# Cross-attention scores of a decoder layer: 64-row product pairs on two partition halves instead of stacked 128-row products

## The edit

The keys are no longer stacked by high and low. Keys 0 to 511 lie on partitions 0 to 63 and keys 512 to 1023 on partitions 64 to 127, with the high parts in `k_h` and the low parts in `k_l`. A block of scores is six products of 64 rows: high query by high keys, high query by low keys, low query by high keys, each once for either key half, with the two halves issued one after the other. The product of the two low parts is no longer formed. The query tiles and the counts and sizes of the copies and subtractions are as before.

```diff
+KCH = M // 2
...
-        k_st = sx("k_st", [P, B, 2, M], F32R)
+        k_h = sx("k_h", [P, B, 2, KCH], F32R)
+        k_l = sx("k_l", [P, B, 2, KCH], F32R)
...
 def high_k(unit, b, c, heads_=(0, 1), bank=MISC):
-    act.activation(k_st[rows, b, h, c * 512:c * 512 + 512], banks[rows, bank], ACT.Copy)\
+    act.activation(k_h[64 * c:64 * c + 64, b, h], banks[64 * h:64 * h + 64, bank], ACT.Copy)\
...
 def low_k(unit, b, c, heads_=(0, 1), bank=MISC):
-    dve.tensor_tensor(k_st[other, b, h, cols], banks[rows, bank], k_st[rows, b, h, cols].bitcast(F32),
+    dve.tensor_tensor(k_l[keys, b, h], banks[rows, bank], k_h[keys, b, h].bitcast(F32),
...
 def score(head, unit, b, h, q, prologue=False):
-    for c in range(2):
-        dst = banks[:, S_BANK + 2 * (q % 2) + c]
-        keys = k_st[:, b, h, c * 512:(c + 1) * 512]
-        pe.matmul(dst, q_hh[:, b, h, q * P:(q + 1) * P], keys, start=True, stop=False)
-        mm = pe.matmul(dst, q_ll[:, b, h, q * P:(q + 1) * P], keys, start=False, stop=True)
+    cols = slice(q * P, (q + 1) * P)
+    for i, (qs, ks) in enumerate(((q_hh, k_h), (q_hh, k_l), (q_ll, k_h))):
+        for c in range(2):
+            rows = slice(64 * c, 64 * c + 64)
+            mm = pe.matmul(banks[:, S_BANK + 2 * (q % 2) + c], qs[rows, b, h, cols], ks[rows, b, h],
+                           start=(i == 0), stop=(i == 2))
     mm.then_inc(sx_ps, 1)
```

More of the change, by code:

```diff
@@ L743, in high_k @@
                 for h in heads_:
-                    rows = slice(64 * h, 64 * h + 64)
-                    act.activation(k_st[rows, b, h, c * 512:c * 512 + 512], banks[rows, bank], ACT.Copy)\
+                    act.activation(k_h[64 * c:64 * c + 64, b, h], banks[64 * h:64 * h + 64, bank], ACT.Copy)\
                         .then_inc(mh_ok, 1)
@@ L1131, in low_k @@
             def low_k(unit, b, c, heads_=(0, 1), bank=MISC):
-                cols = slice(c * 512, c * 512 + 512)
+                keys = slice(64 * c, 64 * c + 64)
                 for h in heads_:
-                    rows, other = slice(64 * h, 64 * h + 64), slice(64 - 64 * h, P - 64 * h)
+                    rows = slice(64 * h, 64 * h + 64)
                     dve.wait_ge(mh_ok, halves(unit, f"k{c}") + h + 1)
-                    dve.tensor_tensor(k_st[other, b, h, cols], banks[rows, bank], k_st[rows, b, h, cols].bitcast(F32),
+                    dve.tensor_tensor(k_l[keys, b, h], banks[rows, bank], k_h[keys, b, h].bitcast(F32),
                                       ALU.subtract).then_inc(misc_out if h else half_out, 1)
```

## What the kernel has to compute

```python
qh = (q @ Wq).reshape(B, N, 16, 64).transpose(0, 2, 1, 3)
kh = (kv @ Wk).reshape(B, M, 16, 64).transpose(0, 2, 1, 3)
vh = (kv @ Wv).reshape(B, M, 16, 64).transpose(0, 2, 1, 3)
scores = jnp.einsum('bhnd,bhmd->bhnm', qh, kh) * 64 ** (-0.5)
attn = jax.nn.softmax(scores, axis=-1)
out = jnp.einsum('bhnm,bhmd->bhnd', attn, vh)
```

## Where the time went without the edit

| what | value |
|---|---|
| median of three executions | 1015.89 us (1015.83 to 1017.35) |
| span of the profiled execution | 1014.7 us |
| busy in the span | PE 92%, VectorE 68%, ScalarE 61%, GpSimd 34% |
| busy between 300 and 400 us (cross-attention) | PE 98.85, PE weight loads 80.75, VectorE 83.98, ScalarE 89.85 us of 100 |
| granted TensorE clock between 300 and 400 us | 1.00 |

### One profiled run, no edit

The page is one execution under the profiler, slowest core; times in us unless marked ns, Lnnn a source line. Parts: engine busy times, 40 slices in busy tenths (PEclk is TensorE's granted clock), DMA queues, the critical chain, the costliest instruction groups (busy, mean ns, idle before and its releaser), DMA issues.

```text
span 1014.7 us, 16469 instructions
## 1 busy us (share of the span) xinstructions
PE 928.7 (92%) x4996; PEld 740.5 (73%) x4996; DVE 688.5 (68%) x1022; ACT 617.7 (61%) x1156; POOL 342.5 (34%) x423
## 2 busy tenths in 40 slices
PE   2489897699999999999999999897899999999997
PEld 2357686488787778788787778596677777777775
DVE  6446555788888888888888888555655555555554
ACT  1466655598899898898899898744222222222222
POOL 5133334052232424242232422163244433433440
PEclk9779998799999999999999999899999999999999
DMA  4000000000000000000000000201011111111111
GB/s 146 0 1 1 1 0 0 1 16 17 1 16 0 16 0 16 0 0 16 0 0 0 0 0 1 60 6 32 32 47 47 47 44 35 46 47 47 47 31 42
DMA packets 10778, 21.62 MB, mean 21 GB/s; under 512 B 2465, under 2 KB 5153, under 8 KB 10530
## 3 DMA queue, kind: packets, MB, share of 16 engines
q1 hardware_dynamic: 10754, 21.32, 6.7%
HBM read 20.27 MB, written 1.05 MB: 21 GB/s over the span
## 4 chain that ended last, share of the span: by engine, by line
PE 62%; DVE 15%; issue 12%; ACT 8%; POOL 2%; DVEq 0%; DMA 0%; ACTq 0%; POOLq 0%; SPq 0%
PE banks L1739 8%; PE banks L1737 8%; PE banks L1738 8%; PE banks L1501 6%; DVE nmax L1141 3%; PE banks L1512 3%; DVE pT_l L1147 3%; PE banks L1697 3%; PE banks L1513 3%; PE banks L1699 3%; PE banks L1698 3%; PE banks L1491 3%; PE banks L1394 3%; PE banks L1492 2%; DVE k_st L1136 2%
## 5 line engine op out<-in xcount | busy, mean ns | idle before, releaser
L1147 DVE TENSOR_TENSOR pT_l<-banks,pT_h 128x512 fp32r<-128x512 f32 x256 | 168.0, 687 | 60.3 <-ACT pT_h L762 56.0
L1141 DVE TENSOR_REDUCE nmax<-banks 128x1 f32<-128x1024 f32 x128 | 156.7, 1224 | 9.6 <-PE banks L1492 3.5
L1501 PEld LDWEIGHTS banks<-ident,probs 128*128 128x128 f32 x1024 | 121.3, 140 | 46.5 <-DVE pT_l L1147 22.1
L1501 PE MATMUL banks<-ident,probs 128*128 128x128 f32 x1024 | 149.9, 274 | 5.1 <-DVE pT_l L1147 2.6
L762 ACT ACTIVATE pT_h<-banks 128x512 fp32r<-128x512 f32 x256 | 144.7, 597 | 9.2 <-PE banks L1501 4.9
L756 ACT ACTIVATE probs<-banks,nmax 128x1024 f32<-128x1024 f32 x128 | 142.7, 1115 | 6.3 <-DVE nmax L1141 5.2
L1512 PE MATMUL banks<-pT_h,v_hl 128*128 128x512 f32 x256 | 120.7, 471 | 3.6 <-DVE pT_l L1147 3.3
L1737 PE MATMUL banks<-nT_h,wf_h 128*128 128x512 f32 x272 | 118.8, 437 | 1.6 <-DVE hid L1269 1.6
L885 ACT ACTIVATE hid_h<-hid 128x512 fp32r<-128x512 f32 x68 | 43.0, 632 | 123.6 <-DVE hid L1272 111.9
L532 POOL TENSOR_TENSOR o_all<-o_all,o_low 64x512 f32 (+1 forms) x32 | 41.2, 1286 | 205.9 <-ACT o_low L769 205.9
L1739 PE MATMUL banks<-nT_h,wf_l 128*128 128x512 f32 x272 | 107.5, 395 | 0.0
(11 more groups left out here) (237 smaller groups left out, 1976.8 us busy)
## 6 DMA issues: line engine op xcount, KB each, us to landing
wf_raw<-wf_dram SPq DMA_DIRECT2D x34, 384.0 KB, 3.0
wraw<-wx_dram SPq DMA_DIRECT2D x8, 384.0 KB, 3.0
x_sb<-x_dram SPq DMA_DIRECT2D x2, 512.0 KB, 4.0
ctxT<-ctxT_dram SPq DMA_DIRECT2D x1, 1024.0 KB, 7.9
out_dram<-y_out SPq DMA_DIRECT2D x4, 256.0 KB, 2.5
sel<-sel_dram SPq DMA_DIRECT2D x1, 768.0 KB, 6.7
wqkv<-wqkv_dram SPq DMA_DIRECT2D x1, 384.0 KB, 6.0
wp<-wp_dram SPq DMA_DIRECT2D x1, 256.0 KB, 6.5
```

Source lines behind the costliest of these rows:

```text
L1141: dve.tensor_reduce(nmax[:, h * QB + q:h * QB + q + 1], banks[:, S_BANK + 2 * (q % 2):S_BANK + 2 * (q % 2) + 2] .rearrange("p a n -> p (a ...
L1147: dve.tensor_tensor(pT_l[:, kb % 4], banks[:, PT_BANK + kb % 2], pT_h[:, kb % 4].bitcast(F32), ALU.subtract).then_inc(pTl_ok, 1)
L1501: mm = pe.transpose(banks[:, PT_BANK + kb % 2, q * P:(q + 1) * P], probs[:, h, q, kb * P:(kb + 1) * P], ident[:])
```

## Forecast, written ahead of the run

TensorE was taken to set the cross-attention's pace, ScalarE and VectorE close behind. Saving 0.23 us and paying 0.41 us adds 0.19 us a block, 24 us over 128; less a third absorbed, 16 us more: 1032 us, range 1006 to 1062.

## Timing with the edit

The kernel now needs 0.71% more time.

| | before | after |
|---|---|---|
| median | 1015.86 us (1015.29 to 1017.35, 4 runs) | 1022.96 us (1021.34 to 1023.45, 4 runs) |
| span of the profiled execution | 1014.7 us | 1021.0 us |
| first product of a score to the bias products behind the cross-attention | 187.8 to 650.1 us, 462.3 | 186.8 to 654.0 us, 467.2 |

The change makes the kernel 0.71% slower, ratio 1.0071, 95% interval 1.0056 to 1.0085: 7.1 us. Of the 6.3 us between the two profiled spans, 4.9 lie in the cross-attention; the part ahead of it is 1.0 us shorter and the part behind it 2.4 us longer.

A forecast was written before the change was run, and what follows sets the result against it.

The forecast's parts named there:

- the price of the passages: Cross-attention, TensorE: switching between 128-row and 64-row work and back costs about 0.41 us for each block of scores.
- the share of it that is felt: Cross-attention: waits for VectorE absorb a third of TensorE's 24 us more, leaving 16 us.
- The two halves run side by side: Score blocks on TensorE: six 64-row products take three steps, 0.69 us, saving 0.23 us a block, 29 us in all.
- a whole float32 weight load: Way back to 128-row work on TensorE: a weight load no longer hidden adds 0.11 us.
- The strongest way to the other side: Cross-attention: halves side by side, passages nearly free; up to 29 us leave TensorE, ScalarE stops the gain halfway, 1001 us.
- The other rival: Score blocks on TensorE: halves run one after the other, six products and passages take 1.79 us, kernel near 1115 us.

## Looking back

### Why the kernel became slower, and why the prediction was too high

The prediction was 1032 us (1006 to 1062), 16 us more than before, 70% for slower. Measured were 1022.96 us, 7.1 us more. The direction and the main cause held. Two terms of the size were off: the price of the passages and, above all, the share of it that is felt.

**The main cause: TensorE pays for going from 128-row to 64-row products and back, once for each of 128 blocks of scores, and that is more than the step which the change saves.** With a single 64-row product put into each block of the unchanged kernel, and nothing saved, the kernel took 1044.9 us, 29 us more. With each block made of four pairs of 64-row products, four steps as before the change, it took 1043.1 us, so it is the passage, there and back, that costs and not the number of small products. In the changed kernel the first pair starts 0.32 us after the last 128-row product, not 0.23; the next follows after 0.34 us, as its neighbour's weights were not loaded in time; the first 128-row instruction follows after 0.32 us, and what comes behind it is 0.05 us late, or 0.10 where it is a value product and not transposes. The Trainium skill says under TensorEngine Tiling (Array Packing), Key Properties, that changing the tiling mode, not just the tile, drains the engine; the trace agrees, with a stand of 0.09 us on either side and loads that start only behind it.

**The two halves run side by side: right.** The prediction took this as likely without a row for it. A pair lasts 0.39 to 0.50 us, as one product does, and pairs follow each other after 0.23 us.

**The price of the passages: 0.41 us a block forecast, 0.36 us measured.** The forecast added a whole float32 weight load, 0.11 us, on the way back. Three quarters of the blocks stand in front of four transposes, and there only half of it is felt: the four take 0.41 us to the next product instead of 0.36. In front of a value product, where the other quarter stands, the forecast was right: the next product starts after 0.34 us and not after 0.23. A block in front of transposes costs 0.13 us more, not 0.19: 17 us if all 128 stood so, 18 with the others at 0.19, not 24. This is the smaller of the two mis-sized terms: with a third taken off as forecast, 17 us would still have given 11 us more, not 7.1.

**The share that is felt: the step that failed.** The prediction said that a third is absorbed, because TensorE's weight loads wait 23 us for VectorE in 300 us. In the cross-attention the change costs TensorE 16 to 18 us and makes the stage 4.9 us longer: more than two thirds are absorbed there, not one third. Those waits are 1.1 us for each of the 21 heads in that stretch, more than the 0.76 us a head that the prediction itself wanted to add, so they gave no ground for a third; that number was a guess. Estimated from the starts of all products (every distance put at the shortest tenth of its kind, and the rest counted as waiting), TensorE waited 0.77 us a head before and 0.41 after, while its own work grew by 0.50 us. Nor is the share a constant. The same stage gave back only 6 us when each block had one 128-row step less (29 us of TensorE; 1010.2 us for the kernel), and took 29 us more for the 46 us of passages that a single 64-row product a block puts in (1044.9 us). Before the change the stage stood on the bend between two limits: below it TensorE waits for the split of the probabilities by ScalarE and VectorE, above it TensorE alone counts. With VectorE relieved by a shorter row maximum, the same change was worth 9.8 us (1008.3 to 1018.2 us); the scatter of the runs leaves 6 to 14 us, so it is not shown that more is felt there than the 7.1 us. I had expected 14 to 18. The kernel before gained 7 us by the shorter maximum and still had 0.46 us of waiting a head; that this rest is ScalarE's, busy 90 us of 100, was argued, not tried.

**What of the 7.1 us is not explained.** The cross-attention accounts for 4.9 of the 6.3 us between the profiled spans. Behind it, between 690 and 720 us, the granted clock was 1.00 before and 0.89 after, as these two rows show (the PEclk column is the third from the right), first of before and then of after:

```profile
690.00:720.00 30.00, 25.76 (x133) 19.45 (x132) 21.16 (x92) 11.97 (x18) 6.64 (x9) 1.00 0.09 33
```

```profile
690.00:720.00 30.00, 25.26 (x123) 19.13 (x124) 16.80 (x74) 13.16 (x21) 8.28 (x8) 0.89 0.08 27
```

After, two stretches at 1.2 GHz fall into these 30 us; before, one of the two stood just ahead of them, at 687 us, so one is added. Behind the stage and ahead of the end, the time at 1.2 GHz was 10.2 us before and 13.7 after, about 1.7 us of work lost of the 2.4 us by which this part is longer. It was 13.7 in each of the six kernels of the experiments, faster ones and slower ones alike. So it does not follow the cost of the passages; what sets it, no run tells.

**The strongest way to the other side**, passages that cost nothing, did not come about, and would have given little: with the step saved and no passages at all the kernel took 1010.2 us, not the 1001 us that the prediction set for it. The other rival, halves one after the other and 1115 us, is refuted by the side-by-side pairs. Its time was also mis-added: 1.79 us against 0.91 for 128 blocks is 113 us more, 1129 us, and no row was given for the 14 us less.

### What to carry to other kernels

Splitting a 128-row product into pairs of 64 rows pays only if many pairs stand in one run: here going in and out cost 0.36 us and more, more than one and a half 512-column products, so by this sum a run must save at least two such steps to gain; no run tried one that does. A change of work on an engine is priced by the engine's own time first (distances of starts), and what is felt of it by the waiting that is left in the loop: where that is small, as here 0.77 us in 14.26, a loss is felt in full only beyond it, and a gain only down to the next engine's limit.

### What the runs showed of the hardware that I had not expected

With the three products of one half issued ahead of the three of the other, the six still ran as three pairs, in the same 0.90 us, the two products of a pair 10 ns apart (median of 384 pairs). Products for one row half are thus not held up by earlier ones that wait for the other half. The Trainium skill (TensorE: Matmul & The Clock Gate, The mechanism) has matmuls in strict order of the program, with only the weight loads pulled ahead; this run differs, and the measurement decides. A gain from pairs did not depend on how they were issued, at least over three products a half.

In the self-attention's rows the passage could be read before the change was made: 0.10 and 0.09 us of standing still there, 0.09 and 0.09 in the scores. A load that waits for it is listed under "issue", but also under the semaphore that it happens to carry: of 0.36 us before one load, laid to VectorE's low half of the probabilities, the passage alone accounts for all:

```profile
406.89 0.42 PEld L1503 LDWEIGHTS banks<-ident,probs 128*128 128x128 f32 x4 [0.36 <-DVE pT_l L1148]
```

This is the load behind the block with the halves in turn, whose last pair had begun at 406.56 us: 0.23 us for the pair and 0.09 us for the passage give 406.88. Where such a load is laid to "issue", the gap is 0.36 us as well. Between 210 and 610 us of that kernel's trace 83 blocks stand in front of transposes, and each of these loads begins 0.31 or 0.32 us after the start of the block's last product. VectorE's write had ended 0.46 us or more before it in the 42 that are laid to "issue", and 0.06 to 0.4 us before it in the 41 that are laid to VectorE. The sum of the waits for VectorE in a kernel with passages therefore contains passages too.
